# A macaron block on one core: the same stages, in new orders on all five engine queues

## What was changed

Every queue gets a new order of the same stages. In SyncE's list all weights now come ahead of the first `load`, and `small` behind all of x; `store 0` moves ahead of the last three loads. In GpSimd's list `nrs 3` and `nm 3` stand inside `kv 0`, where they stood inside `kv 1`. ScalarE's list has 15 table loads, where it had 17. TensorE's list keeps its three `warm` stages (18 matmuls whose results nobody reads). Five waits are added, each on the former reader of a buffer with two halves or of a bank: ahead of `z`, `osq`, `og` and `hid` from unit 2 on, and ahead of the first `ffn` on TensorE. The diff shows the first part of each list, and all waits:

```diff
@@ -92,80 +92,77 @@
     "sync": stages(
-        "x 0, x 1, x 2, small, x 3, wload wv, wload wk, x 4, x 5, wload wq, wload w2, wload w3, wload wg, "
...
+        "x 0, wload wv, x 1, x 2, x 3, x 4, x 5, small, wload wk, wload wq, wload w2, wload w3, wload wg, wload "
+        "wo, wload w1, wload wl, load 0 0, load 0 2, load 0 4, load 0 6, load 0 1, load 0 3, load 0 5, load 0 7, "
...
     "gpsimd": stages(
-        "bias, xb 0, xb 1, xb 2, xs 1 0, xs 1 1, wvc, xb 3, xs 1 2, xs 1 3, nbz, nm 0, kv 0 0, kv 0 2, kv 0 4, "
-        "kv 0 6, kv 0 1, kv 0 3, kv 0 5, kv 0 7, kv 0 8, kv 0 10, kv 0 12, kv 0 14, kv 0 9, kv 0 11, kv 0 13, "
-        "kv 0 15, nm 1, kv 1 0, kv 1 2, kv 1 4, kv 1 6, kv 1 1, kv 1 3, kv 1 5, nm 2, nrs 3, kv 1 7, nm 3, "
...
+        "bias, xb 0, xs 1 0, xs 1 1, xs 1 2, xb 1, nbz, xb 2, xb 3, wvc, xs 1 3, xs 1 4, xb 4, xb 5, nm 0, nm 1, "
+        "nm 2, kv 0 0, kv 0 2, kv 0 4, kv 0 6, kv 0 1, kv 0 3, nrs 3, kv 0 5, kv 0 7, kv 0 8, kv 0 10, kv 0 12, "
+        "kv 0 14, nm 3, kv 0 9, kv 0 11, kv 0 13, kv 0 15, kv 1 0, kv 1 2, kv 1 4, kv 1 6, kv 1 1, nrs 4, kv 1 3, "
+        "nm 4, kv 1 5, kv 1 7, kv 1 8, kv 1 10, kv 1 12, kv 1 14, kv 1 9, kv 1 11, kv 1 13, xs 1 5, kv 1 15, kv 2 "
...
     "scalar": stages(
-        "cen 1 0, wround, cen 1 1, round 1 0, cen 1 2, round 1 1, xqT 1 0, wqT, xqT 1 1, kg1T, round 1 2, "
-        "cen 1 3, gw, xqT 1 2, nrs 0, nrs 1, cen 1 4, xnT 1 0, xnT 1 1, round 1 3, v 0, z 0, xqT 1 3, k 0, "
-        "nrs 2, k 1, a 0, cen 1 5, z 1, perm, table silu, g 0, v 1, table exp, xnT 1 2, table silu, round 1 4, "
-        "xin 0, g 1, g 2, xqT 1 4, table exp, a 1, k 2, norm1 3, v 2, osq 0, xnT 1 3, z 2, round 1 5, xin 1, "
...
+        "cen 1 0, wround, round 1 0, cen 1 1, cen 1 2, xqT 1 0, wqT, cen 1 3, cen 1 4, round 1 1, kg1T, round 1 "
+        "2, nrs 0, xqT 1 1, xqT 1 2, gw, xnT 1 0, round 1 3, round 1 4, v 0, cen 1 5, z 0, k 0, nrs 1, xqT 1 3, "
+        "xqT 1 4, nrs 2, perm, a 0, round 1 5, xnT 1 1, v 1, xqT 1 5, table silu, g 0, xnT 1 2, k 1, table exp, z "
+        "1, norm1 3, a 1, v 2, k 2, z 2, osq 0, xnT 1 3, rstd 0, xin 0, table silu, g 1, xin 1, g 2, xin 2, sq 0, "
+        "g 3, norm1 4, table exp, a 2, norm2 0, osq 1, z 3, xnT 1 4, k 3, xnT 2 0, v 3, rstd 1, table silu, silu "
...
     "tensor": stages(
-        "wquant, xqT 1 0, xqT 1 1, ffn 1 0, gate1T, ffn 1 1, gatew, xqT 1 2, warm 5, xnT 1 0, ffn 1 2, xnT 1 1, "
-        "v 0, kz 0, q 0, xqT 1 3, kz 1, ffn 1 3, warm 5, q 1, v 1, xnT 1 2, g 0, warm 8, g 1, g 2, xqT 1 4, "
-        "kz 2, sum 0 0, sum 0 1, v 2, sum 0 2, sum 0 3, xnT 1 3, q 2, var 0, v 3, sum 1 0, sum 1 1, wo 0, "
-        "xqT 1 5, ffn 1 4, sum 1 2, sum 1 3, q 3, var 1, xnT 2 0, kz 3, ffn 1 5, wo 1, up 0 0, up 0 1, up 0 2, "
-        "sum 2 0, xnT 1 4, xnT 2 1, down 0 0, down 0 1, up 1 0, up 1 1, up 1 2, sum 2 1, down 0 2, xnT 1 5, v 4, "
...
+        "xqT 1 0, wquant, ffn 1 0, gate1T, warm 5, xqT 1 1, gatew, xqT 1 2, xnT 1 0, ffn 1 1, ffn 1 2, v 0, kz 0, "
+        "xqT 1 3, q 0, xqT 1 4, warm 5, ffn 1 3, warm 8, xnT 1 1, xqT 1 5, v 1, ffn 1 4, g 0, q 1, xnT 1 2, kz 1, "
+        "kz 2, sum 0 0, sum 0 1, v 2, xnT 1 3, g 1, sum 0 2, q 2, sum 0 3, var 0, g 2, g 3, wo 0, ffn 1 5, sum 1 "
+        "0, kz 3, sum 1 1, sum 1 2, xnT 1 4, sum 1 3, xnT 2 0, q 3, v 3, var 1, up 0 0, up 0 1, wo 1, g 4, down 0 "
...
     "vector": stages(
-        "consts, wmax, stats 1 0, stats 1 1, amax 1 0, stats 1 2, amax 1 1, stats 1 3, amax 1 2, vsum, ffn 1 0, "
-        "ffn 1 1, moments 0, moments 1, stats 1 4, norm1 0, norm1 1, amax 1 3, ffn 1 2, stats 1 5, moments 2, "
-        "decay 0, amax 1 4, norm1 2, scan 0 0, scan 0 2, scan 0 4, scan 0 6, ffn 1 3, scan 0 1, moments 3, "
-        "scan 0 3, scan 0 5, scan 0 7, scan 0 8, scan 0 10, scan 0 12, qs 0 0, qs 0 1, scan 0 14, amax 1 5, "
-        "scan 0 9, scan 0 11, scan 0 13, decay 1, scan 0 15, qs 0 2, qs 0 3, scan 1 0, scan 1 2, scan 1 4, "
-        "scan 1 6, scan 1 1, scan 1 3, scan 1 5, scan 1 7, scan 1 8, og 0, scan 1 10, qs 1 0, scan 1 12, "
...
+        "consts, stats 1 0, wmax, stats 1 1, amax 1 0, stats 1 2, stats 1 3, amax 1 1, amax 1 2, stats 1 4, ffn 1 "
+        "0, vsum, moments 0, amax 1 3, norm1 0, stats 1 5, amax 1 4, ffn 1 1, ffn 1 2, moments 1, moments 2, "
+        "norm1 1, decay 0, amax 1 5, norm1 2, ffn 1 3, scan 0 0, scan 0 2, scan 0 4, moments 3, scan 0 6, scan 0 "
+        "1, ffn 1 4, scan 0 3, qs 0 0, scan 0 5, scan 0 7, scan 0 8, qs 0 1, scan 0 10, moments 4, scan 0 12, "
+        "scan 0 14, scan 0 9, scan 0 11, scan 0 13, decay 1, scan 0 15, qs 0 2, qs 0 3, scan 1 0, scan 1 2, scan "
+        "1 4, scan 1 6, scan 1 1, scan 1 3, scan 1 5, scan 1 7, og 0, scan 1 8, on 0, scan 1 10, scan 1 12, scan "
+        "1 14, scan 1 9, scan 1 11, qs 1 0, qs 1 1, res 0, scan 1 13, scan 1 15, qs 1 2, ffn 1 5, decay 2, qs 1 "
+        "3, moments 5, scan 2 0, scan 2 2, scan 2 4, og 1, scan 2 6, scan 2 1, scan 2 3, scan 2 5, on 1, scan 2 "
...
@@ -679,6 +676,8 @@
                     z = pb[:, T:2 * T]
                     if u == 0:
                         act.wait_ge(nbz_ready, 1)
+                    if u >= 2:
+                        act.wait_ge(gl_ready, u - 1)
                     act.activation(lg[:, u % 2, 0:T], z, ACT.Abs, bias=bz[:, :]).then_inc(lg_step, 1)
                     act.activation(rl[:, u % 2, 0:T], z, ACT.Relu, scale=-1.0, bias=nbz[:, :]).then_inc(rl_ready, 1)
                     act.wait_ge(lg_step, 2 * u + 1)
@@ -723,6 +722,8 @@
                     u = s[1]
                     T = width(u)
                     act.wait_ge(summed, NG * (u + 1))
+                    if u >= 2:
+                        complete(act, ("var", u - 2))
                     act.activation(osq[:, u % 2, 0:2 * T], bank[O_BANK][:, 0:2 * T], ACT.Square).then_inc(osq_ready, 1)
                 elif s[0] == "rstd":
                     u = s[1]
@@ -826,6 +827,8 @@
                     mm.then_inc(full, 1)
                 elif s[0] == "ffn":
                     _, st, u = s
+                    if st == 1 and u == 0:
+                        pe.wait_ge(wqT_ready, 1)
                     pe.wait_ge(xqT_ready[st], u + 1)
                     pb, full = to_fill(s)
                     for i in range(count(u)):
@@ -1124,6 +1127,8 @@
                 elif s[0] == "og":
                     u = s[1]
                     T = width(u)
+                    if u >= 2:
+                        complete(dve, ("wo", u - 2))
                     dve.wait_ge(osq_ready, u + 1)
                     dve.wait_ge(g_ready, u + 1)
                     dve.tensor_tensor(og[:, u % 2, 0:2 * T], gated(u), bank[O_BANK][:, 0:2 * T], ALU.mult
@@ -1148,6 +1153,8 @@
                     _, u, n = s
                     T = width(u)
                     i = PAIRS * u + n
+                    if u >= 2:
+                        dve.wait_ge(x2_full, u - 1)
                     dve.wait_ge(silu_ready, i + 1)
                     pb = complete(dve, ("upb", u, n))
                     if n < PAIRS - 1:
```

More of the change, by code:

```diff
@@ L94 @@
     "sync": stages(
[12 rows of a table removed]
-    "gpsimd": stages(
[12 rows of a table removed]
-    "scalar": stages(
[11 rows of a table removed]
-        "xnT 2 5, silu 4 2, table exp, table silu, silu 5 0, silu 5 1, table exp, table silu, cen 2 3, silu 5 2, "
-        "cen 2 4, round 2 3, round 2 4, xqT 2 3, cen 2 5, round 2 5, xqT 2 4, xqT 2 5"),
-    "tensor": stages(
[12 rows of a table removed]
-    "vector": stages(
[21 rows of a table removed]
[12 rows of a table added]
+    "gpsimd": stages(
[11 rows of a table added]
+    "scalar": stages(
[13 rows of a table added]
+    "tensor": stages(
[11 rows of a table added]
+    "vector": stages(
[20 rows of a table added]
 }
```

## What the kernel has to compute

```python
x = x + 0.5 * ffn(layernorm(x), weight, bias)          # rounded x and weight, 256 x 256
x = x + attn(layernorm(x), ...)
x = x + 0.5 * ffn(layernorm(x), weight, bias)

def attn(x):
    xn = rmsnorm(x) * ln1_w
    q, k, v = xn @ Wq, xn @ Wk * scaling, xn @ Wv      # key width 8, value width 16 per head
    gk = log_sigmoid(xn @ Wkg1 @ Wkg2 + bkg2) / 16
    g = xn @ Wg + bg
    S = S * exp(gk_t) + k_t v_t                        # scan over the 512 tokens of a batch
    o = normalized_per_head(q_t S)
    x = x + (silu(g) * o) @ Wo
    xn2 = rmsnorm(x) * ln2_w
    return x + (silu(xn2 @ W1) * (xn2 @ W3)) @ W2      # hidden width 704
```

## Where the time went without the edit

| | before |
|---|---|
| time, median of 2 runs | 161.97 us |
| the profiled execution: its time, its span | 162.32 us, 160.5 us |
| TensorE matmuls busy | 139.0 us (87%) |
| VectorE busy | 125.1 us (78%) |
| ScalarE busy | 101.4 us (63%), 21.8 us of it in 17 table loads |
| GpSimd busy | 93.3 us (58%) |
| chain of waits by engine | TensorE 50%, VectorE 11%, issue 11%, DMA issue 7% |

### Profiler output for the unedited kernel

The page is one execution under the profiler, slowest core; times in us unless marked ns, Lnnn a source line. Parts: engine busy times, 40 slices in busy tenths (PEclk is TensorE's granted clock), DMA queues, the critical chain, the costliest instruction groups (busy, mean ns, idle before and its releaser), DMA issues.

```text
span 160.5 us, 3271 instructions
## 1 busy us (share of the span) xinstructions
PE 139.0 (87%) x908; PEld 108.6 (68%) x908; DVE 125.1 (78%) x312; ACT 101.4 (63%) x234; POOL 93.3 (58%) x212
## 2 busy tenths in 40 slices
PE   0189998994099899989999999999999999999951
PEld 0145887772087688886877778777687889897620
DVE  2888888799484999999999999998787354145674
ACT  3598699990283676866777423757591864297660
POOL 2679517457978797599996933196863010041570
PEclk9999999999557999999999999999999999999995
DMA  5699036646668898787764266400010002000003
GB/s 144 121 307 333 4 50 106 139 74 102 102 83 155 188 217 145 130 140 142 134 104 74 35 93 103 69 2 0 0 37 0 0 5 95 4 2 0 0 0 133
DMA packets 20947, 14.33 MB, mean 89 GB/s; under 512 B 3697, under 2 KB 20417, under 8 KB 20929
## 3 DMA queue, kind: packets, MB, share of 16 engines
q1 hardware_dynamic: 20512, 13.73, 43.1%
q10 hardware_dynamic: 416, 0.39, 0.7%
HBM read 4.68 MB, written 1.05 MB: 36 GB/s over the span
## 4 chain that ended last, share of the span: by engine, by line
PE 50%; DVE 11%; issue 11%; SPq 7%; DMA 6%; ACT 6%; POOL 6%; DVEq 0%; ACTq 0%; POOLq 0%
PE bank L778 24%; PE bank L942 10%; SPq L467 6%; DVE kv L1109 4%; PE bank L824 4%; DMA kv<-v_sb 4%; POOL kv L555 4%; PE bank L905 3%; DMA half_bias<-L_ffn_bias 3%; PE bank L884 2%; PE bank L834 2%; DVE qs L1122 2%; PE bank L894 2%; ACT cen L642 1%; PE bank L787 1%
## 5 line engine op out<-in xcount | busy, mean ns | idle before, releaser
L555 POOL TENSOR_TENSOR kv<-kv,k_sb 128x128 f32<-128x128 f32 (+1 forms) x96 | 50.2, 551 | 16.6 <-DMA kv<-v_sb 11.0
L1109 DVE TENSOR_TENSOR_SCAN kv<-bank,kv 128x128 f32<-128x128 f32 (+1 forms) x96 | 47.8, 537 | 4.0 <-POOL kv L555 3.4
L778 PE MATMUL bank<-xT,w 128*128 128x128 f32 (+1 forms) x240 | 37.9, 311 | 0.6 <-DVE hid L1154 0.6
L778 PEld LDWEIGHTS bank<-xT,w 128*128 128x128 f32 x240 | 33.7, 191 | 3.5 <-issue 1.4
L942 PE MATMUL bank<-w,hid 128*128 128x256 f32 (+1 forms) x96 | 24.4, 393 | 0.0
L600 ACT ACT_TABLE_LOAD x17 | 21.8, 1283 | 0.3
L1122 DVE TENSOR_TENSOR qs<-kv,bank 128x512 f32<-128x512 f32 (+1 forms) x24 | 19.9, 849 | 1.7 <-PE bank L884 1.6
L942 PEld LDWEIGHTS bank<-w,hid 128*128 128x128 f32 (+1 forms) x96 | 16.9, 189 | 5.4 <-issue 3.8
L824 PE MATMUL bank<-ident,cen 128*128 128x128 f32 x64 | 13.1, 322 | 7.7 <-ACT cen L661 6.1
L824 PEld LDWEIGHTS bank<-ident,cen 128*128 128x128 f32 x64 | 8.3, 159 | 12.6 <-ACT cen L661 6.4
L581 POOL TENSOR_TENSOR xin<-x,half_bias 128x256 f32<-128x256 f32 (+1 forms) x6 | 5.4, 906 | 15.8 <-DVE x L1165 15.8
(11 more groups left out here) (111 smaller groups left out, 246.1 us busy)
## 6 DMA issues: line engine op xcount, KB each, us to landing
kv<-v_sb SPq DMA_DIRECT2D x64, 64.0 KB, 2.4
kv<-v_sb SPq DMA_DIRECT2D x32, 128.0 KB, 3.8
w<-L_attn_W SPq DMA_DIRECT2D x3, 640.0 KB, 6.0
x_in<-L_attn_x SPq DMA_DIRECT2D x4, 128.0 KB, 3.2
x_in<-L_attn_x SPq DMA_DIRECT2D x2, 256.0 KB, 3.6
out<-x_in SPq DMA_DIRECT2D x4, 128.0 KB, 1.8
out<-x_in SPq DMA_DIRECT2D x2, 256.0 KB, 2.3
w_in<-L_ffn_weight ACTq DMA_DIRECT2D x1, 256.0 KB, 3.4
```

The lines of the kernel that those rows point to most:

```text
L555: pool.tensor_tensor(slot, slot, k_sb[:, tokens(u)], ALU.mult).then_inc(kv_ready, 1)
L778: mm = pe.matmul(dst, weights[k], xT[:, k, tokens(u)], start=(k == 0), stop=(k == KC - 1))
L1109: dve.tensor_tensor_scan(slot, bank[u % 2][:, 0:T], slot, first, ALU.mult, ALU.add).then_inc(scanned, 1)
```

## Measured

Change in run time: -4.8%.

The kernel after takes 154.24 us (median of 11 runs, 152.77 to 155.82) against 161.57 us on the same chips (median of 10). The ratio is 0.9518, 95% interval 0.9482 to 0.9555, so the time falls by 4.8%, about 7.8 us of 161.97 us. Each ratio in this document leaves out the executions more than 1.5% above the fastest of their kernel, and a median does not, so the two can differ, by 0.8% at most here. The profiled execution took 154.38 us, with a span of 152.6 us.

A forecast was written before the change was run, and what follows sets the result against it. TensorE was taken as the limit, VectorE close behind. Hole and slow clock, together 8.4 us, were cut to a net 5.5 us, the five waits cost 0 us: 162.0 - 5.5 = 156.5 us, range 152.5 to 161 us.

The forecast's parts named there:

- one hole as the cause of the whole gain: Net 5.5 us from an earlier `nm 3`, which ends TensorE's wait before unit 3's transposes and the low clock after it.
- The hole and the slow clock: TensorE idle 6.14 us before unit 3's transposes, then about 2.3 us lost at lower clock from 44.1 to 50.6 us.
- The discount for VectorE: 8.4 us cut to 5.5 us: VectorE idles only 0.3 us from 60 to 90 us, so TensorE running ahead soon waits.
- The rival: Early `wo`, `w1`, `wl` delay kv transfers; two or three new holes of 2 to 3 us, 166 us; slower chance 0.08.
- The tail: Last 10.5 us, from `x2 5` to the store, TensorE busy 5.3 us: a chain that no order shortens.
- The start: The beginning of the kernel: claimed to stay as it was.
- The five waits: The added waits name readers that are long done, so they cost 0 us.

## Review

### Why the prediction was right, and where it was wrong

**Direction and range: right.** 156.5 us was predicted, with 152.5 to 161 us; 154.24 us was measured. The main cause was named in part: the kernel before left TensorE idle for 6.14 us in front of the transposes of unit 3, because GpSimd made that unit's norm factor (`nm 3`) only at 42.9 us, behind all of `kv 0` and half of `kv 1`. The kernel after makes it at 33.7 us and the hole is gone. With `nrs 3` and `nm 3` (and `nrs 4` and `nm 4` behind them) put back, and nothing else, the kernel after took 162.40 us, 8.2 us more.

**The step that failed: one hole as the cause of the whole gain.** The prediction took the gain from the early `nm 3` and mentioned the early weights only as a danger. With only the norm stages early (`nm 1` to `nm 3` and `nrs 3`) in the old kernel the time fell by 1.1 us. A second limit stood right behind the hole: w1, the 640 KB weight of the first `up`, was issued behind 40 kv transfers at 51.6 us and landed at 58.4 us, and the first `up` started at 58.52 us. With w1, wo and wl put back there in the kernel after, the ratio to the kernel before went from 0.9518 to 0.986: 5.5 us of 7.8 us lost (between 4 and 7 us by the intervals) by the place of three weights in one queue. The main cause of the measured outcome is therefore that two waits in series are gone: the one for `nm 3`, without whose removal nothing is gained (8.2 us if undone), and the one for w1, without whose removal most of it is lost (5.5 us if undone). The two numbers must not be added: each wait hides the other. Both removals are needed, but they are not enough: together in the old kernel they gave 2.4 us (ratio 0.9853, 0.9761 to 0.9946). The rest needs the new lists around them, and there the next wait was seen (2.71 us for the norm factor `mrs 0`, late in GpSimd's old list), but not tested. So it is partly luck that the sum came near: it left out a wait that would have cost 5.5 us, and the change happened to remove it.

**The hole and the slow clock, 8.4 us together: right in the new lists, wrong in the old.** The hole was 6.14 us. The slow clock was put at 2.3 us; the window of 44.1 to 51.0 us at 0.58 of the clock says 6.9 x 0.42 = 2.9 us. In the kernel after, with the late norm stages put back, the two cost what they last: 5.5 us of hole and 2.7 us of slow clock, and the first `up` is 8.1 us late. In the old kernel they did not: with the hole filled by 26 unread matmuls, the clock stayed full, v took 1.97 us instead of 3.07 us, and the kernel gained nothing that can be told from zero (ratio 0.9967, 0.9925 to 1.001): TensorE waited 2.54 us for w1. Time won at a hole is lost again if a later stage still waits for something that doesn't come earlier.

**The discount for VectorE: too large in the complete kernel.** The 8.4 us were cut to 5.5 us because VectorE was nearly full from 60 us on; 7.8 us were measured. But VectorE's 6.6 us of idle time from 30 to 60 us fell to 0.55 us: it caught up in the same place as TensorE. Of the 6.6 us, 1.50 and 0.52 us were waits for products of GpSimd in and behind its block of `nm` and `nrs` stages at 40.3 to 42.9 us, 0.88 us was a wait for `osq 0`, which stood behind `norm1 3` in ScalarE's queue, and 1.64 us one for TensorE's late sums. Those sums were late by the hole and the slow clock, so these 4.5 us go back to the same late `nm 3`. With the old lists around it VectorE did bind: with only the norm stages early, TensorE waited 1.02 and 1.38 us for its products. In the complete kernel its longest wait for them is 0.8 us. Three moves rebuilt in the old kernel (the early norm stages, the early weights, and two `g` stages as ready work behind `var 0`) gave a ratio of 0.9836, a third of the gain. What the other moves of the change are worth one by one stays open. Between the spans of that rebuild and of the kernel after lie 4.0 us. Some 2.5 us of them lie ahead of the first `up`, where TensorE has many waits of 0.4 to 1.4 us: the `up` comes 1.3 us later, with 1.2 us less work done. Some 1.5 us lie behind it.

**The rival, slower by late kv transfers (166 us): not seen.** Three more weights ahead of the first load did not hold it up: SyncE sent it at 21.05 us, against 20.71 us before, and GpSimd's waits for kv transfers between 20 us and the first `up` fell from 11.0 to 1.6 us. A new hole of the feared kind came only with SyncE's new list in the old kernel, which took 165.48 us: `store 0` waited in that queue for `ffn 2 0`, and three kv transfers behind it went out at 116.9 us. That list paid only together with the others.

**The tail: right. The start: not the same, but without cost.** From the end of the last `down` the two kernels take 8.3 and 8.2 us. The prediction took the start as unchanged. TensorE's first matmul comes at 9.82 us instead of 7.50 us, and TensorE is busy 8.9 us of the first 20 us instead of 11.8 us. But the kv loads start within 0.4 us of where they did, and the work is made up before the first `up`.

**The five waits: 0 us, open.** They were not run alone. In the trace of the kernel after no wait is listed in front of `z`, `osq` or `og` that names the former reader, and those of `hid` name the `up` product and `silu`, not `down`. The first `ffn` has its weight loads wait 0.6 us for `wqT`, and before TensorE waited 0.3 us for the same. So nothing there speaks against 0 us.

The Trainium skill, page "PSUM — Partial Sum Buffer", section "Engine vs sequencer instructions", says that the queues of ScalarE, VectorE and GpSimd are strict FIFO. The traces agree: before, ScalarE stood 6.5 us in front of `norm1 3` until 42.95 us, and `v 2` behind it was copied only at 43.95 us, though its product was done at 37.2 us.

The Trainium skill, page "Perfetto Trace Analysis", section "DMA Instruction — HWDGE (DVE, Sync)", says that the profile shows the time a sequencer spends on such an instruction and not the movement of the data, so that one which looks fast may still be waiting for its data to be moved. The traces agree: w1's instruction takes 0.79 us in the kernel before, and its reader starts 6.9 us after the issue.

### What to carry to other kernels

When a queue is strictly in order, read behind the largest wait for the next one before pricing it: ask what each later stage needs and when that lands, the slow weight transfers too. A transfer that lands just as its reader comes shows almost no wait (0.38 us of the weight loads here) and is still the next limit. Test a cause both ways, added to the old kernel and taken from the new one: 1.1 us one way and 8.2 us the other is a sign of limits in series. And a list of one queue can't be judged alone: the same SyncE list belongs to the faster kernel and makes the old one 3.6 us slower.

### What the runs showed of the hardware

- The clock stays low after the idle time is over. Before, the mean granted clock was 0.58 from 44.1 to 51.0 us (a mean of the two levels, 1.2 and 2.4 GHz), though TensorE was busy throughout, behind 6.1 us of idle time. With only the norm stages early no wait there was over 1.4 us, and the mean still fell to 0.55 from 44 to 51 us; with the early weights as well it stayed at 1.00 there and fell to 0.81 from 51 to 60 us, behind a wait of 2.71 us.
- The 640 KB weight w1 landed 6.8, 7.1, 7.3 and 7.4 us after its issue in the four traces in which it went out amid kv transfers. At 10.1 us, ahead of them, the equally large w3 took 6.0 us.
- Two `ACT_TABLE_LOAD` fewer saved 2.6 us of ScalarE's busy time (1283 ns each), at an engine that has slack.
